# B's rows broadcast from three bfloat16 parts, and a decay ring of two steps, in a selective-scan kernel on eight cores

### What does this kernel compute?

```python
x_dbl = einsum('bkdl,kcd->bkcl', xs, x_proj_w)    # ranks, B and C rows of each direction
delta = softplus(dts @ dt_w + dt_b)
def step(h, inp):
    u_l, d_l, B_l, C_l = inp
    h = h * exp(d_l[..., None] * A) + (d_l * u_l)[..., None] * B_l[:, :, None, :]
    y = einsum('bkdn,bkn->bkd', h, C_l)
```

### What was edited?

The broadcast of B reads three bfloat16 parts of each row, placed at 32 partitions apiece, and one bfloat16 selector, in one matmul of 96 rows. The parts are made once a chunk: SyncE loads three copies of B's rows from the scratch in HBM, ScalarE rounds them to bfloat16, GpSimd subtracts, ScalarE rounds the rest, GpSimd subtracts again. The first chunk keeps the float32 matmul. `PROJ` and `RANK` change places in the table, and B's and C's rows are stored earlier. The decay ring goes from three steps to two. `OWN`, the passes that `fills` counts as a step's own, goes from 10.5 to 8.5.

```diff
-RING = 3
+RING = 2
-OWN, KEEP, ROOM = 10.5, 14, 19
+OWN, KEEP, ROOM = 8.5, 14, 19
     "tensor": {
-        ("prep", RANK): (16,), ... ("prep", PROJ): (20,),
+        ("prep", PROJ): (16,), ... ("prep", RANK): (20,),
     "scalar": {
-        ("prep", RANK): (17,), ... ("prep", PROJ): (21,),
+        ("prep", PROJ): (17,), ... ("prep", RANK): (21,), ("split", 0): (22, 25),
     "gpsimd": {
+        ("split", 0): (22, 26),
     "sync": {
-        ("prep", PROJ): (24,),
+        ("prep", PROJ): (19,), ("split", 0): (20,),
...
+        sel_parts = sb("sel_parts", [3 * 32, 2, NPAIRS, 128], BF16)
+        b_parts = [sel[0:3 * 32, 0:NPAIRS // 2, :].rearrange("p a b -> p (a b)").bitcast(BF16).rearrange("p (k t) -> p k t", k=2),
+                   sb("b_parts", [3 * 32, 2, T], BF16)[:, :, :]]
+        b_rest = ysq[0:3 * 32, :, :]
...
+            def load_rest(c):
+                sp.wait_ge(crow_out, 16 * (c + 1))
+                if c >= 2:
+                    sp.wait_ge(post_full, at(c - 2, OUT, VARIED))
+                for j in range(3):
+                    for pair in range(2):
+                        sp.dma_start(b_rest[32 * j:32 * j + 32, pair, :],
+                                     d["crow"][c % 2].rearrange("(a k r) t -> a k r t", a=2, k=2)[pair, :, 0:N, :]).then_inc(split_in, 16)
...
-                ranks = slice(32 * k, 32 * k + 32)
-                pe.matmul(b_bank[:, :], sel[ranks, n, :], proj[ranks, c % 2, :], start=True, stop=True).then_inc(b_ready, 1)
+                if c:
+                    if s == 0:
+                        pe.wait_ge(split_pool, 2 * c)
+                    pe.matmul(b_bank[:, :], sel_parts[:, k % 2, n, :], b_parts[c % 2][:, k // 2, :], start=True, stop=True).then_inc(b_ready, 1)
+                else:
+                    ranks = slice(32 * k, 32 * k + 32)
+                    pe.matmul(b_bank[:, :], sel[ranks, n, :], proj[ranks, 0, :], start=True, stop=True).then_inc(b_ready, 1)
...
+            def split(c, part):
+                if part == 0:
+                    act.wait_ge(split_in, 6 * 16 * c)
+                    if c >= 2:
+                        act.wait_ge(b_ready, driven_no(c - 1, 0))
+                    act.activation(b_parts[c % 2], b_rest, ACT.Copy).then_inc(split_act, 1)
+                else:
+                    act.wait_ge(split_pool, 2 * c - 1)
+                    act.activation(b_parts[c % 2][0:64], b_rest[0:64], ACT.Copy).then_inc(split_act, 1)
...
+                elif what == "split":
+                    rows = slice(0, 32 if part else 64)
+                    pool.wait_ge(split_act, 2 * c - 1 + part)
+                    pool.tensor_tensor(b_parts[c % 2][rows] if part else b_rest[rows], b_rest[rows], b_parts[c % 2][rows],
+                                       ALU.subtract).then_inc(split_pool, 1)
```

More of the change, by code:

```diff
@@ L77 @@
 NV = len(DELTAS)
-MEAN, VAR, CONV_A, CONV_B, RANK, PROJ, GATE_A, GATE_B = range(8)
+MEAN, VAR, CONV_A, CONV_B, PROJ, RANK, GATE_A, GATE_B = range(8)
 USES = 8
@@ L93 @@
         ("turn", 3): (8,), ("prep", CONV_B): (9, 10, 11), ("turn", 4): (12,), ("post", 0): (13, 15), ("dt", 5): (14,),
-        ("prep", RANK): (16,), ("post", 1): (17,), ("turn", 5): (19,), ("prep", PROJ): (20,), ("dt", 0): (21,),
+        ("prep", PROJ): (16,), ("post", 1): (17,), ("turn", 5): (19,), ("prep", RANK): (20,), ("dt", 0): (21,),
         ("turn", ROWS): (22,), ("dt", 1): (23,), ("prep", GATE_A): (24,), ("prep", GATE_B): (25,), ("prep", MEAN): (26,),
@@ L100 @@
         ("turn", 3): (9,), ("prep", CONV_B): (12,), ("turn", 4): (13,), ("post", 0): (14, 16), ("dt", 5): (15,),
-        ("prep", RANK): (17,), ("post", 1): (18, 20), ("turn", 5): (20,), ("prep", PROJ): (21,), ("dt", 0): (22,),
+        ("prep", PROJ): (17,), ("post", 1): (18, 20), ("turn", 5): (20,), ("prep", RANK): (21,), ("split", 0): (22, 25), ("dt", 0): (22,),
         ("turn", ROWS): (23,), ("dt", 1): (24,), ("prep", GATE_A): (25,), ("prep", GATE_B): (26,), ("prep", MEAN): (27,),
@@ L108 @@
     "gpsimd": {
-        ("dt", 2): (1,), ("dt", 3): (6,), ("dt", 4): (8,), ("dt", 5): (15,), ("post", 1): (20, 20), ("dt", 0): (22,), ("dt", 1): (24,),
+        ("dt", 2): (1,), ("dt", 3): (6,), ("dt", 4): (8,), ("dt", 5): (15,), ("post", 1): (20, 20), ("dt", 0): (22,), ("dt", 1): (24,), ("split", 0): (22, 26),
         ("prep", VAR): (30,),
@@ L113 @@
         ("late", 0): (3,), ("prep", MEAN): (4,), ("dt", 2): (7,), ("dt", 3): (13,), ("dt", 4): (15,), ("dt", 5): (22,),
-        ("prep", PROJ): (24,), ("dt", 0): (28,), ("dt", 1): (30,),
+        ("prep", PROJ): (19,), ("split", 0): (20,), ("dt", 0): (28,), ("dt", 1): (30,),
     },
@@ L118 @@
                         key=lambda place: place[0]) for engine, places in STEPS_OF.items()}
-START = [("prep", 0, n) for n in (MEAN, VAR, CONV_A, CONV_B, RANK, PROJ)] + [("dt", 0, 0), ("dt", 0, 1)] + [
+START = [("prep", 0, n) for n in (MEAN, VAR, CONV_A, CONV_B, PROJ, RANK)] + [("dt", 0, 0), ("dt", 0, 1)] + [
     ("turn", 0, ROWS), ("turn", 0, 0), ("turn", 0, 1),
@@ L155, in chunk_of @@
         return c + 1 if n < 2 else c
+    if what == "split":
+        return c + 1
     if what == "turn":
@@ L277, in space_block @@
         zeros_set, edged = sem("zeros_set"), sem("edged")
+        split_in, split_act, split_pool = sem("split_in"), sem("split_act"), sem("split_pool")
         rows_full, rows_out = sem("rows_full"), sem("rows_out")
@@ L293, in space_block @@
         act_silu = lambda i: (6, 8, 11, 12)[i]
-        ACT_RANK, ACT_PROJ = 9, 10
+        ACT_PROJ, ACT_RANK = 9, 10
         PA = 12
@@ L304, in space_block @@
         TURN_OF = {n: i for i, n in enumerate((ROWS, 0, 1, 2, 3, 4, 5))}
-        NFIRST, NCONST = 6, 12
+        NFIRST, NCONST = 6, 13
         def at(c, per, n):
@@ L359, in _ @@
                              (w_proj_b[DB:128, :, :, :], d["w_proj"][DA:DN]), (one_row[:, :], d["one_row"]),
-                             (w_dt[:, :, :], d["w_dt"]), (a_neg[:, :, :, :], d["a_logs"]), (sel[:, :, :], d["sel"]),
+                             (w_dt[:, :, :], d["w_dt"]), (a_neg[:, :, :, :], d["a_logs"]), (sel[:, :, :], d["sel"]), (sel_parts[:, :, :, :].bitcast(mybir.dt.uint16), d["sel_parts"]),
                              (fold[:, :], d["fold"]), (d_all[:, :, :], d["d_all"]), (out_gb[:, :, :], d["out_gb"]),
@@ L450, in work_part @@
                     copy_unit(c, n)
+                elif what == "split":
+                    load_rest(c)
                 elif n == MEAN:
@@ L604, in prep @@
                     take_bank(prep_act, at(c, PA, ACT_RANK if which else ACT_PROJ), bank=bank)
-                    if which and not c:
+                    if not (which or c):
                         pe.wait_ge(const_in, 16 * NCONST)
-                    if which:
+                    if not which:
                         pe.wait_ge(prep_act, at(c, PA, act_silu(1)))
@@ L839, in post @@
                         act.wait_ge(post_dve, at(c - 1, QD, 1))
+                    act.wait_ge(split_pool, 2 * min(c + 1, chunks - 1))
                     act.wait_ge(prep_pool, at(min(c + 2, chunks - 1), PP, POOL_PAD))
@@ L867, in work_part @@
                     dt(c, n)
+                elif what == "split":
+                    split(c, part)
                 elif what == "turn":
@@ L1551, in layout @@
     sel = sel.reshape(128, NPAIRS, 128)
+    one = 0x3F80
+    sel_parts = np.zeros((3, 2, N, 2, NPAIRS, 128), np.uint16)
+    for n in range(NPAIRS):
+        for odd in range(2):
+            sel_parts[:, odd, n, odd, n, :DB] = one
+            sel_parts[:, odd, NPAIRS + n, odd, n, DB:] = one
+    sel_parts = sel_parts.reshape(3 * 32, 2, NPAIRS, 128)
     proj = np.zeros((DN, K, 2, 32), np.float32)
@@ L1581, in layout @@
         "fold": np.concatenate([np.eye(DB, dtype=np.float32)] * 2, 0),
-        "sel": sel,
+        "sel": sel, "sel_parts": sel_parts,
         "w_in": f(L0_conv_in_proj_w),
```

### What does the profiler show before the change?

One profiled execution on the slowest core, in us unless ns is written; L12 is line 12 of the kernel. 1 busy time (PEld: TensorE's weight loads), 2 busy tenths in 40 slices (PEclk: granted clock), 3 DMA queues, 4 the chain that ended last, 5 costly groups with the idle time before them and its releaser, 6 DMA issues. The chain is left out here.

```text
span 1569.8 us, 15545 instructions; the slowest of 8 cores (1552.1 to 1569.8 us)
## 1 busy us (share of the span) xinstructions
PE 1317.1 (84%) x4485; PEld 465.4 (30%) x4522; DVE 1227.8 (78%) x999; ACT 1166.3 (74%) x2070; POOL 1125.6 (72%) x460
## 2 busy tenths in 40 slices
PE   3689888888899889988888889998998788854986
PEld 1223332323233223322233223323333223211432
DVE  2077989898988888898879897988798998904464
ACT  3678896899688968897789788877887777413574
POOL 3067888789778977797779787988788888811252
PEclk9769989998999889998999899988998998956997
DMA  5434564546343633543343444343434453202000
GB/s 151 93 79 94 119 136 82 110 120 138 76 123 90 137 99 90 126 126 104 96 123 104 118 110 121 108 121 102 118 95 121 113 130 88 60 12 50 1 1 21
DMA packets 78927, 153.13 MB, mean 98 GB/s; under 512 B 17077, under 2 KB 18457, under 8 KB 78714
## 3 DMA queue, kind: packets, MB, share of 16 engines
q1 hardware_dynamic: 78842, 152.13, 38.6%
HBM read 97.03 MB, written 4.65 MB: 65 GB/s over the span
## 5 line engine op out<-in xcount | busy, mean ns | idle before, releaser
L1017 POOL TENSOR_TENSOR hs<-hs,c_all 128x1536 f32<-128x1536 f32 x256 | 881.9, 3448 | 234.0 <-DVE hs L931 199.6
L931 DVE TENSOR_TENSOR_SCAN hs<-decay,drive 128x1024 f32<-128x1024 f32 (+1 forms) x360 | 696.3, 1958 | 3.7 <-PE drive L523 3.7
L766 ACT ACTIVATE decay<-dd,a_neg 128x504 f32<-128x504 f32 x688 | 441.8, 704 | 22.1 <-DVE hs L931 20.0
L924 DVE TENSOR_TENSOR drive<-dd,b_bank 128x1024 f32<-128x1024 f32 (+1 forms) x288 | 285.8, 1025 | 114.4 <-PE b_bank L517 113.5
L548 PE MATMUL y_a<-hs,fold 128*64 128x512 f32 x1024 | 316.2, 671 | 3.9 <-POOL hs L1017 3.6
L517 PE MATMUL b_bank<-proj,sel 32*128 32x512 f32 x368 | 215.7, 666 | 48.5 <-DVE drive L924 39.8
L728 ACT ACTIVATE drive_rows<-du_rows,b_rows 128x192 f32<-128x192 f32 x576 | 212.8, 441 | 0.0
L548 PE MATMUL y_b<-hs,fold 128*64 128x512 f32 x512 | 164.0, 670 | 0.0
L591 PE MATMUL work<-pad,w_tap 97*128 97x512 f32 x270 | 143.5, 668 | 2.9 <-POOL pad L1041 2.9
L931 DVE TENSOR_TENSOR_SCAN hs<-decay,b_bank 128x512 f32<-128x512 f32 x72 | 86.8, 1206 | 56.5 <-PE b_bank L523 56.4
L517 PEld LDWEIGHTS b_bank<-proj,sel 32*128 32x128 f32 x368 | 56.0, 190 | 210.8 <-DVE drive L924 95.8
(11 more groups left out here) (197 smaller groups left out, 1363.1 us busy)
## 6 DMA issues: line engine op xcount, KB each, us to landing
c_all<-crow_scratch SPq DMA_DIRECT2D x512, 128.0 KB, 3.2
dd<-stage SPq DMA_DIRECT2D x192, 256.0 KB, 4.9
b_all<-crow_scratch SPq DMA_DIRECT2D x160, 128.0 KB, 3.4
crow_scratch<-proj SPq DMA_DIRECT2D x8, 256.0 KB, 3.3
image<-in_x SPq DMA_DIRECT2D x4, 384.0 KB, 6.6
act_scratch<-hs SPq DMA_DIRECT2D x1, 1536.0 KB, 7.5
hact<-act_scratch SPq DMA_DIRECT2D x8, 192.0 KB, 2.7
hprep<-act_scratch SPq DMA_DIRECT2D x7, 192.0 KB, 5.0
```

Of the source, the lines that this page charges most:

```text
L766: i = act.activation(dst[:, 0 if t == TILES - 1 and s in POOLED else t, :, lo:hi], src[:, t, :, lo:hi], ACT.Exp, scale=a_neg[:, k, t, n:n ...
L924: dve.tensor_tensor(drive[:, tiles, :], dd[:, place_no(c, k) % PLACES, tiles, 1, :], b_bank[:, :].rearrange("p (o t) -> p o t", o=1).broad ...
L931: dve.tensor_tensor_scan(dst, dec, drv, 0.0, ALU.mult, ALU.add).then_inc(done, 1)
L1017: pool.tensor_tensor(r, r, c_all[:, at(c, NS, s) % CRING, :].rearrange("p (o t) -> p o t", o=1).broadcast_to([128, TILES, T]), ALU.mult).t ...
```

### How long did it take before?

| | |
|---|---|
| median time | 1570.28 us |
| profiled execution, its own time | 1571.6 us |
| its span on the slowest core | 1569.8 us |
| spans of the eight cores | 1552.1 to 1569.8 us |
| granted TensorE clock, mean of core 0 | 0.893 of full speed |
| busy, TensorE / VectorE / ScalarE / GpSimd | 84% / 78% / 74% / 72% |
| DMA queues of data | 38.6% of 16 engines |

### What happened to the run time?

Change in run time: +3.0%.

The kernel became slower: 1618.78 us, median of 11 runs, against 1573.64 us (10 runs), a ratio of 1.0296 with a 95% interval of 1.0259 to 1.0333, or 45 us. The span of the slowest core in the profiled execution grew from 1569.8 to 1616.4 us. The mean granted clock of the dies is 0.899, against 0.897 before, so the clock is not the cause. The ratios compare fast runs alone, and the medians beside them can contain runs of a slower state, so a ratio is not exactly the quotient of its two medians.

What follows compares the result with a forecast made beforehand. VectorE, idling for TensorE, was taken to set the pace, with three engines close to the limit. The sum was 1570 - 55 (broadcast waits) + 18 (ring) + 8 (splitting), about 1541 us, between 1508 and 1583.

Steps and rivals of the forecast that it cites:

- What bounds the stage: Chunk stage: VectorE sets the pace and idles for TensorE; in 150 us they are busy 133 and 134, ScalarE 120.
- A bfloat16 broadcast: Broadcast of B on TensorE: about 0.3 us instead of 1.17, taking 0.9 us off 161 steps; chunk 0 unchanged.
- VectorE's waits lose about half: VectorE's 113.5 us of waits for the broadcast of B should lose about half, some 55 us.
- the splitting: Making B's bfloat16 parts adds about 2.3 us of ScalarE a chunk, seven times; half shows, 8 us.
- The extra fills: TensorE: up to two more fills a step give back time mostly in light steps, where TensorE waits anyway.
- The ring of two: Decays wait for the scan two steps before: mean 0.25 us on 72 turned steps, 18 us, nothing elsewhere.
- The strongest way to the other side: Ring chain before turned scans costs 58 us, broadcast saves only 25: about 1611 us; slower by over 2% given 0.15.

### Why was the prediction wrong?

The prediction was 1541 us, the measured time 1618.8 us. **The main cause of the slowdown is the decay ring of two steps, that is, two slots in place of three for the decays that ScalarE makes and VectorE's scans use up. That one line, put into the kernel before, costs 71 us (1645.2 against 1574.5 us), while the rest of the change, with three slots, saves 30 us (1544.6 us).** In the changed kernel the lost slot is worth 74 us (1618.8 against 1544.6 us), at a mean granted clock of 0.899 against 0.901 to 0.903, so the clock is not what it costs. The changed kernel with three slots leaves out the convolution's own taps for the second tile, which reads those of the first in matmuls of the same number and shape.

- *What bounds the stage: VectorE, which idles for TensorE, with three engines close to the limit.* Right, and more so than the sum allowed for. ScalarE was busy for 120 of 150 us and had 218 us of waiting put into its order where it had had 81.
- *A bfloat16 broadcast takes about 0.3 us in place of 1.17, 0.9 us off 161 steps.* Nearly right: 0.39 us, so about 0.8 us less. The 0.3 us came from a row in which fills overlapped, three records in 0.82 us; the median fill took 0.38 us.
- *VectorE's waits lose about half, 55 us, and the splitting gives back 8, so 47 us net.* Right in kind and too large: all of the change but the ring saved 30 us. VectorE's wait for the broadcast fell by only 18 us (from 113.5 to 95). Its waits for the short one lasted 1.2 us each, three times the matmul, so mostly TensorE started it late, and a shorter matmul does not help there. The splitting took ScalarE 14.6 us in all, 2.1 us a chunk against the 2.3 assumed; that half of it shows in the time was not tried. The subtractions, 29.8 us of GpSimd, stood in the sum at nothing, and what they cost was not tried either.
- *The extra fills give back time mostly where TensorE waits anyway.* Not contradicted: with the old count of fills in the changed kernel the time was 1632 us, no better, but at a granted clock of 0.863 against 0.899, and no run has the old count with three slots.
- *The ring of two costs 18 us, 0.25 us on each of 72 turned steps and nothing elsewhere.* This is the step that failed; it costs 71 to 74 us. "ScalarE is seldom further ahead" was read off one place, a stretch where decays began 0.18 us after the scan that a ring of two would wait for. Over the run ScalarE was often ahead: with two slots it waited 218 us for scans ahead of its decays, with three 79 to 81 us, of which 43 to 45 us were for a tile that lies outside the ring. And the cost does not stay in turned steps. ScalarE takes its work in order, so the scaled rows and the work on the shared bank come later, TensorE waits for them in its own order, and the broadcast comes late. With the ring alone changed, VectorE's wait for a broadcast that had not changed grew from 113.5 to 166.9 us, and that for the turned drive only from 56.4 to 68.8 us.
- *The strongest way to the other side: the ring delays decays, then scaled rows, then the turned scan, 1611 us.* The right culprit at nearly the right time, by a path that carries about a third at most. Scaled rows made ahead of the decays brought the changed kernel to 1569.2 us, 50 us less. But the same move gained 22 us with three slots as well, so some 27 us of the ring's cost went through the rows, and with two slots the gain showed at the broadcast (from 108.0 to 74.8 us of waiting) and hardly ahead of the turned scans (from 60.7 to 57.8 us). The other 47 us stayed: VectorE's waits with two and with three slots then differ by 20 us for broadcasts, 24 us for turned drives and 5 us for decays. With all of ScalarE's other work ahead of the decays too (1568.3 us), the late broadcasts went, 20.9 us of waiting where there had been 108.0, and 104 us of waiting for the decays themselves came in their place. How much of the 47 us each piece of work behind ScalarE's wait accounts for stays open.

### What carries over to other kernels?

A ring's last slot is not spare because its consumer never waits for it. Before taking one away, count how long the producer would stand idle, over the whole stretch and not in one place, and follow what stands behind it in its order to the engine that sets the pace. The room for the new buffers has a price in time, and that price belongs in the sum before the gain does. Where a wait cannot be avoided, put ahead of it the work that others are waiting for: the scaled rows ahead of the decays gave 22 us with three slots and 50 us with two. There is a limit to it: with the rest of ScalarE's work ahead of the decays as well, the decays came late and nothing more was gained.

### What did the runs show of the hardware?

- A matmul of 512 bfloat16 columns from 96 rows took 0.39 us, against 1.17 us for the float32 one from 32 rows that it replaced. A fill of 512 bfloat16 columns from 128 rows took 0.38 us, so here the number of rows hardly mattered.
- With the fills' count lowered again in the changed kernel the mean granted clock fell from 0.899 to 0.863, and the kernel was 13 us slower by the medians with less work on TensorE; that the clock is the reason is likely and was not tried apart.
